# Two-layer window attention: alternating score matmuls, shared PSUM banks, and a plain fp32 output product

### What does this kernel compute?

```python
qkv = xw @ qkv_w + qkv_b                     # xw: windows of group_norm(x), (-1, 49, 128)
attn = einsum('whqd,whkd->whqk', q, k) * scale
attn = softmax(attn + mask_or_bias, axis=-1)
out = einsum('whqk,whkd->whqd', attn, v).reshape(-1, 49, 128)
out = out @ proj_w + proj_b
x = x + out                                  # done twice, A then B; all float32
```

### What was edited?

- The scores of a strip are one group of 16 matmuls that alternates between the two pairs of heads, that is between channels 0-63 and 64-127 of its operands and between the two banks; before, eight matmuls of one pair were followed by eight of the other.
- The values go to the first bank of the transposes, the output product and the statistics' column sums to the bank of the queries.
- The transposes of a strip move to the next step, behind the projections of keys and queries; the probabilities get two buffers; the transposes load 113 columns in place of 128.
- The output product is one plain fp32 product in place of three fp32r ones; ACT's high part and POOL's low part of the outputs are gone.
- DVE adds the table and takes the maxima of both pairs of heads in one instruction each, in a new order; ACT and POOL have a new order too. A step of DVE now takes the maxima, subtracts them, and sums the exponentials of the same strip.

The diff, cut to its core (blank lines left out):

```diff
-HP_ORDER = (1, 0)
...
-        v_bank, y_bank = score_banks[:, HP_ORDER[1], :], pt_banks[:, HP_ORDER[0], :]
-        stat_cols = k_bank[:, TOK:TOK + 2]
+        v_bank, y_bank = pt_banks[:, 0, :], q_bank
+        stat_cols = q_bank[:, TOK:TOK + 2]
...
-        probs = sb("probs", [128, HEADS, PAIRS, WPAD])
+        probs = [sb(f"probs{i}", [128, HEADS, PAIRS, WPAD]) for i in range(2)]
...
+        def heads_of(st, half):
+            return probs[st.n % 2][:, 2 * half:2 * half + 2]
...
             def step(u, before, prev, cur, nxt, after):
-                if after is not None and after.strip % STRIPS == 0:
-                    publish(after.stream, after.strip // STRIPS)
+                later = step_at(u + 3)
+                if later is not None and later.n > 0 and later.strip % STRIPS == 0:
+                    publish(later.stream, later.strip // STRIPS)
+                at_phase(cur, (SPREAD, PAD), statistics)
+                if after is not None:
+                    low_part(after)
                 if cur is not None:
                     normalise_probs(cur, 0)
                     normalise_probs(cur, 1)
-                if after is not None:
-                    low_part(after)
-                if prev is not None:
-                    pool.wait_ge(o_hi_done, prev.n + 1)
-                    nc.gpsimd.tensor_tensor(o_lo[:, :], o_t[:, :], o_hi[:, :].bitcast(F32), ALU.subtract)\
-                        .then_inc(o_lo_done, 1)
-                at_phase(cur, (SPREAD, PAD), statistics)
...
+            def exponentials(st, half):
+                at_least(act, shifted, st.n * 2 + half + 1)
+                at_least(act, pt_done, 2 * st.n - 2)
+                nc.scalar.activation(heads_of(st, half).rearrange("p h j k -> p j h k")[:, :, :, 0:N],
+                                     logits[:, half], ACT.Exp).then_inc(exp_done, 1)
...
+            def take_outputs(st, a):
+                at_least(act, o_done, st.n + 1)
+                at_least(act, y_done, st.n)
+                src = o_banks[:, a, 0:PAIRS * N].rearrange("p (w i j) -> p w i j", i=WS, j=WS)
+                dst = o_t[:, :].rearrange("p (i w a j) -> p w a i j", w=PAIRS, a=2, j=WS)[:, :, a]
+                nc.scalar.activation(dst, src, ACT.Identity, bias=b_qkv[st.stream][:, 2:3]).then_inc(o_copied, 1)
...
             def step(u, before, prev, cur, nxt, after):
+                if nxt is not None:
+                    copy_keys(nxt, 0)
+                    copy_queries(nxt)
                 if prev is not None:
                     copy_probs(prev, 0)
+                if after is not None:
+                    high_part(after)
+                if prev is not None:
                     copy_probs(prev, 1)
-                for half in range(2):
-                    if cur is not None:
-                        exponentials(cur, half)
-                    if nxt is not None:
-                        copy_keys(nxt, half)
                 if nxt is not None:
-                    at_least(act, q_done, nxt.n + 1)
-                    nc.scalar.activation(q_t[:, :], q_bank[:, 0:TOK], ACT.Identity, bias=b_q_scaled[nxt.stream][:, :],
-                                         scale=SCALE[nxt.stream]).then_inc(q_copied, 1)
-                if after is not None:
-                    at_least(act, norm_done, after.n + 1)
-                    nc.scalar.copy(xn_hi[:, :].rearrange("p (w q) -> p w q", q=N), windows_of(xn[after.parity]))\
-                        .then_inc(hi_done, 1)
+                    copy_keys(nxt, 1)
+                if cur is not None:
+                    exponentials(cur, 0)
+                    exponentials(cur, 1)
+                if prev is not None:
+                    take_outputs(prev, 0)
                 if nxt is not None:
-                    at_least(act, v_done, nxt.n + 1)
-                    nc.scalar.copy(v_sb[nxt.n % 3][:, :, :].rearrange("p b c -> p (b c)"), v_bank).then_inc(v_copied, 1)
+                    copy_values(nxt)
                 if prev is not None:
-                    at_least(act, o_done, prev.n + 1)
-                    at_least(act, o_lo_done, prev.n)
-                    for a in range(2):
-                        src = o_banks[:, a, 0:PAIRS * N].rearrange("p (w i j) -> p w i j", i=WS, j=WS)
-                        dst = o_t[:, :].rearrange("p (i w a j) -> p w a i j", w=PAIRS, a=2, j=WS)[:, :, a]
-                        nc.scalar.activation(dst, src, ACT.Identity, bias=b_qkv[prev.stream][:, 2:3])\
-                            .then_inc(o_copied, 1)
+                    take_outputs(prev, 1)
                 at_phase(cur, (MEAN, VAR), stat_copy(act), order="BA")
-                if prev is not None:
-                    at_least(act, o_copied, 2 * prev.n + 2)
-                    at_least(act, y_done, prev.n)
-                    nc.scalar.copy(o_hi[:, :], o_t[:, :]).then_inc(o_hi_done, 1)
...
-            def add_table(st, k):
-                hp = HP_ORDER[k]
-                at_least(dve, scores_done, st.n * 2 + k + 1)
-                scores = score_logits(hp)
+            def add_table(st):
+                at_least(dve, scores_done, st.n + 1)
                 if st.stream == "A":
                     last = int(st.strip % STRIPS == STRIPS - 1)
                     first = 0 if last else PAIRS - 1
-                    table = mask_tab[:, (last * PAIRS + first) * N:(last + 1) * PAIRS * N]
-                    table = bass.AP(table.tensor, table.offset, [table.ap[0], [N, PAIRS - first], [0, 2], [1, N]])
-                    nc.vector.tensor_tensor(scores[:, first:], scores[:, first:], table, ALU.add).then_inc(biased, 1)
+                    table = mask_tab[:, last, first * 2 * N:]
+                    table = bass.AP(table.tensor, table.offset, [table.ap[0], [0, 2], [1, (PAIRS - first) * 2 * N]])
+                    scores = pair_scores(slice(0, 2), first)
+                    nc.vector.tensor_tensor(scores, scores, table, ALU.add).then_inc(biased, 1)
                 else:
-                    if k == 0:
-                        at_least(dve, bias_in, (N + 1) * 16)
-                    table = bias_tab[:, 2 * hp * N:(2 * hp + 2) * N]
-                    table = bass.AP(table.tensor, table.offset, [table.ap[0], [0, PAIRS], [N, 2], [1, N]])
+                    if st.strip == 0:
+                        dve.wait_ge(bias_in, (N + 1) * 16)
+                    table = bass.AP(bias_tab, 0, [bias_tab[:, :].ap[0], [2 * N, 2], [0, PAIRS], [1, 2 * N]])
+                    scores = pair_scores(slice(0, 2)).rearrange("p b (j c) -> p b j c", c=2 * N)
                     nc.vector.tensor_tensor(scores, scores, table, ALU.add).then_inc(biased, 1)
-            def row_max(st, k):
-                hp = HP_ORDER[k]
-                at_least(dve, biased, st.n * 2 + k + 1)
-                nc.vector.tensor_reduce(neg_max[:, hp], score_logits(hp), AX.X, ALU.max, negate=True)\
-                    .then_inc(max_done, 1)
-            def subtract_max(st, k):
-                hp = HP_ORDER[k]
-                at_least(dve, max_done, st.n * 2 + k + 1)
-                top = neg_max[:, hp]
+            def row_max(st):
+                at_least(dve, biased, st.n + 1)
+                scores = pair_scores(slice(0, 2)).rearrange("p b (r k) -> p b r k", k=N)
+                nc.vector.tensor_reduce(neg_max[:, :, :, :].rearrange("p b j h -> p b (j h)"), scores,
+                                        AX.X, ALU.max, negate=True).then_inc(max_done, 1)
+            def subtract_max(st, half):
+                at_least(dve, max_done, st.n + 1)
+                top = neg_max[:, half]
                 top = bass.AP(top.tensor, top.offset, [top.ap[0], [2, PAIRS], [1, 2], [0, N]])
-                nc.vector.tensor_tensor(logits[:, hp], score_logits(hp), top, ALU.add).then_inc(shifted, 1)
+                nc.vector.tensor_tensor(logits[:, half], pair_scores(half).rearrange("p (j h k) -> p j h k", h=2, k=N),
+                                        top, ALU.add).then_inc(shifted, 1)
...
             def step(u, before, prev, cur, nxt, after):
-                if cur is not None:
-                    sum_probs(cur, 0)
                 if after is not None:
                     normalise(after)
                 if cur is not None:
-                    invert_sums(cur, 0)
-                    sum_probs(cur, 1)
-                    invert_sums(cur, 1)
+                    row_max(cur)
                 earlier = step_at(u - 3)
                 if earlier is not None and earlier.stream == "A":
                     x1_stats(earlier)
@@ -718,16 +715,19 @@
                         chunk_stats(c)
                 if cur is not None and cur.stream == "A" and cur.strip + STAT_LEAD < TOTAL:
                     chunk_stats(cur.strip + STAT_LEAD)
-                at_phase(cur, (CHAN,), lambda phase, s, image: channel_stats(s, image))
+                if cur is not None:
+                    subtract_max(cur, 0)
```

(159 more changed lines are left out.)

42 lines of the change are left out of this document (13 added, 29 removed).

### What did one profiled run look like?

The page is one execution under the profiler, slowest core; times in us unless marked ns, Lnnn a source line. Parts: engine busy times, 40 slices in busy tenths (PEclk is TensorE's granted clock), DMA queues, the critical chain, the costliest instruction groups (busy, mean ns, idle before and its releaser), DMA issues.

```text
span 806.7 us, 37043 instructions; the slowest of 8 cores (803.0 to 806.7 us)
## 1 busy us (share of the span) xinstructions
PE 782.6 (97%) x15568; PEld 702.3 (87%) x15568; DVE 715.4 (89%) x1738; ACT 715.5 (89%) x1570; POOL 489.9 (61%) x642
## 2 busy tenths in 40 slices
PE   4799999999999999999999999999999999999996
PEld 4689898898998898988888898888889899898994
DVE  4799999999999999999999999998988988988884
ACT  0499999999999999999999999999999999999995
POOL 1266576666765756656666666656666566666563
PEclk9699999999999999999999999999999999999997
DMA  7300110011111011111101111000000000000011
GB/s 219 91 4 3 46 51 25 23 44 44 29 44 44 27 40 38 45 33 45 40 31 45 34 33 48 24 13 23 23 12 24 23 14 22 24 33 32 34 42 42
DMA packets 22317, 30.42 MB, mean 38 GB/s; under 512 B 4823, under 2 KB 21128, under 8 KB 22152
## 3 DMA queue, kind: packets, MB, share of 16 engines
q1 hardware_dynamic: 21032, 27.65, 11.0%
q10 hardware_dynamic: 1120, 0.40, 0.2%
HBM read 15.16 MB, written 12.85 MB: 35 GB/s over the span
## 4 chain that ended last, share of the span: by engine, by line
PE 88%; DVE 4%; ACT 3%; issue 2%; DMA 2%; ACTq 0%; POOL 0%; SPq 0%; POOLq 0%; DVEq 0%
PE low_banks L768 24%; PE low_banks L792 16%; PE low_banks L781 14%; PE o_banks L807 10%; PE k_bank L758 3%; PE q_bank L758 3%; PE low_banks L820 3%; PE q_bank L761 3%; PE k_bank L761 3%; PE low_banks L821 3%; PE k_bank L759 3%; PE q_bank L759 3%; PE low_banks L822 3%; DMA ident<-in_ident 1%; ACT probs L498 1%
## 5 line engine op out<-in xcount | busy, mean ns | idle before, releaser
L454 POOL TENSOR_TENSOR probs<-probs,inv_sums 128x392 f32<-128x392 f32 x256 | 212.4, 852 | 230.8 <-DVE inv_sums L701 230.6
L768 PE MATMUL low_banks<-k_pair,q_t 64*49 64x98 f32 x4096 | 213.2, 251 | 1.0 <-ACT q_t L534 0.2
L768 PEld LDWEIGHTS low_banks<-k_pair,q_t 64*49 64x49 f32 x4096 | 182.5, 121 | 20.3 <-issue 2.5
L476 POOL TENSOR_TENSOR o_lo<-o_t,o_hi 128x392 fp32r<-128x392 f32 x128 | 132.0, 1031 | 54.3 <-ACT o_hi L556 54.3
L507 ACT COPY probs_t<-low_banks 128x392 f32<-128x392 f32 x256 | 112.1, 488 | 45.2 <-PE low_banks L781 45.2
L662 DVE TENSOR_TENSOR logits<-low_banks,neg_max 128x392 f32<-128x392 f32 x256 | 143.5, 561 | 4.4
L653 DVE TENSOR_REDUCE neg_max<-low_banks 128x8 f32<-128x392 f32 x256 | 143.4, 560 | 4.4
L498 ACT ACTIVATE probs<-logits 128x392 f32<-128x392 f32 x256 | 138.1, 540 | 6.0 <-DVE logits L662 4.5
L694 DVE TENSOR_REDUCE sums<-probs 128x8 f32<-128x392 f32 x256 | 138.8, 542 | 3.0
L781 PE MATMUL low_banks<-ident,probs 113*128 113x113 f32 x1024 | 127.8, 268 | 1.5 <-DVE y_t L678 1.4
L443 POOL TENSOR_TENSOR xn_lo<-xn,xn_hi 128x392 fp32r<-128x392 f32 x128 | 121.0, 945 | 12.1 <-ACT xn_hi L538 12.1
(11 more groups left out here) (108 smaller groups left out, 1304.1 us busy)
## 6 DMA issues: line engine op xcount, KB each, us to landing
out<-y_t SPq DMA_DIRECT2D x64, 196.0 KB, 2.1
xr<-in_x SPq DMA_DIRECT2D x56, 206.5 KB, 2.6
xr<-in_x SPq DMA_DIRECT2D x8, 295.0 KB, 2.9
bias_tab<-in_bias_rev SPq DMA_DIRECT2D x49, 0.8 KB
mask_tab<-in_mask SPq DMA_DIRECT2D x1, 196.0 KB, 5.9
w_qkv_B<-in_qkv_w_B SPq DMA_DIRECT2D x1, 192.0 KB, 6.2
w_qkv_A<-in_qkv_w_A ACTq DMA_DIRECT2D x1, 192.0 KB, 6.4
group_avg<-in_group ACTq DMA_DIRECT2D x1, 64.0 KB, 4.3
```

Source lines behind the costliest of these rows:

```text
L454: nc.gpsimd.tensor_tensor(heads, heads, inv, ALU.mult).then_inc(probs_done, 1)
L476: nc.gpsimd.tensor_tensor(o_lo[:, :], o_t[:, :], o_hi[:, :].bitcast(F32), ALU.subtract)\
L768: last = nc.tensor.matmul(score_banks[half * WPAD:half * WPAD + N, hp, j * 2 * N:(j + 1) * 2 * N], q_t[channels, win * N:(win + 1) * N], k ...
```

### How fast was the old version?

| | before |
|---|---|
| median of 3 runs | 807.95 us (807.77 to 808.79) |
| profiled execution, span of the slowest core | 806.7 us (cores 803.0 to 806.7) |
| PE busy | 782.6 us (97%) |
| ACT busy | 715.5 us (89%) |
| DVE busy | 715.4 us (89%) |
| POOL busy | 489.9 us (61%) |
| DMA, mean | 38 GB/s |
| granted TensorE clock, by core | 0.982 to 0.992 |

### Faster or slower?

The edit saved 6.3% of the run time.

The changed kernel takes 757.65 us (median) against 808.37 us before: ratio 0.9372, 95% interval 0.9356 to 0.9387, so 51 us faster. The prediction was 745 us with a range of 718 to 772.

The account below looks back on a forecast made before the run. TensorE was taken to bound the middle at 5.98 us a step; scores saving 0.65, output product losing 0.2 and transposes saving 0.05 gave about 5.45, raised to 5.5 for returning waits: 745 us, range 718 to 772.

Parts of the forecast that it names:

- TensorE bounds the step: Middle of the run: TensorE's pieces follow without a gap, 5.98 us a step, 128 steps making 765 of 808 us.
- The scores come to 0.83 to 1.1 us: Score matmuls on TensorE: alternated, three to four run at once instead of about two, saving 0.65 us per step from 1.60.
- The risk: opposite operand halves that write the same output half don't overlap, 950 us: Score matmuls: 13 units of 0.2 us instead of 8, 1.0 us more per step; chance of slower 0.07.
- The plain output product loses 0.2 us: Output product on TensorE: from three instructions of 0.18 us to two of 392 columns, 0.7 to 0.8 us.
- Narrower transposes save 0.05 us: Transposes on TensorE: narrower ones save perhaps 0.05 us per step.
- VectorE falls to about 5.3 us a step: VectorE: merging maxima and tables takes some 30 us off its 715, since a second instruction's fixed part goes.
- A step of 5.5 us, 745 us in all: Whole kernel: summed step about 5.45 us, taken as 5.5 because some waits return with three engines within 0.3 us.

### Why was the prediction right on the direction and the range, and 13 us too low?

The main cause of the gain is the score group on TensorE. Between its first matmul and the next group's it took 1.60 us of a step of 5.97 us, and it takes 0.87 us after the change. Two parts of the change do this together. First, the bank that the second pair of heads writes no longer holds the values, so that the second pair doesn't wait for their copy. Second, the two pairs use opposite halves of the operand partitions and write different banks, and in alternating order they run at the same time: eight matmuls of one pair alone start over 0.68 us, and sixteen alternated ones over 0.69 us. With the order by pairs put back into the changed kernel it took 791.55 us in place of 757.65, with a group of 1.25 us: 34 us of the gain are lost without the alternation. With the alternation alone put into the kernel before it took 888.48 us: it needs the freed bank. The operand halves and the banks change together in every run, so which of the two lets the pairs overlap is not shown. The Trainium skill ("TensorE: Matmul & The Clock Gate", Part 3, The mechanism) describes matmuls in different row groups of the array as running concurrently. The trace agrees: the second pair of heads adds less than 0.02 us to the 0.68 us of the first.

Point by point:

- **TensorE bounds the step.** Right for the kernel before. It was read from the chain of waits, which had no gap between groups of matmuls.
- **The scores come to 0.83 to 1.1 us, because alternating operand halves lets three to four instructions overlap.** Right in size (0.87 us), in part by luck. The old 1.60 us were read as pure work that alternation would shorten by 0.65 us. About 0.35 us of them were the second pair's late start behind the value copy, hidden in a merged row of 32 instructions. With pairs in order and the bank free the group takes 1.25 us, so the alternation itself is worth 0.38 us and the bank, which the sum had no term for, the rest.
- **The risk: opposite operand halves that write the same output half don't overlap, 950 us.** It did not come. The two matmuls of one window write the same output half; alternated, all their records start within 33 ns, and the next window's start 123 ns behind the first, as they do with one pair alone.
- **The plain output product loses 0.2 us.** The sign was right and the size too high. Put alone into the kernel before, it made the step 0.11 us longer and the time 820.34 us against 808.94.
- **Narrower transposes save 0.05 us.** Wrong: the transposes start 97 ns apart with 128 columns loaded and 99 ns apart with 113. Their group even got longer, 0.76 to 0.87 us in the changed kernel with pairs in order: the output product now follows them, and it starts 180 ns after the last transpose where the key projection started after 28. The values got shorter in exchange, 1.09 to 0.98 us: behind the attention matmuls their first two instructions started 213 ns apart, behind the output product 109 ns; the others are 112 ns apart in both.
- **VectorE falls to about 5.3 us a step.** This is the step that failed. Merging maxima and tables was to take some 30 us off VectorE's 715. Its row of maxima fell by 20 us and its rows of table additions by 23 (111.5 to 88.7), but such rows overlap their neighbours and don't add up: in the two runs in which the normalisation was kept out of GpSimd's way, VectorE was busy for 693.4 and 688.5 us, 22 and 27 us less than before. In the changed kernel it stayed at 711.4 us, since the normalisation went from 61.1 to 97.6 us. The new order puts it behind the inverse sums and the table addition, so that it meets GpSimd's product of the probabilities; in 54 of 128 steps it takes 1.13 us there where it takes 0.48 alone. So VectorE bound the first stage, where only stream A runs, at 5.96 us a step (there every step also has two statistics instructions), where TensorE's step had been 5.97, and much of the middle at 5.49, while TensorE would have allowed 5.40. The prediction had no term for an instruction that its new place makes longer. The Trainium skill ("SBUF — State Buffer", SBUF: two separate sides) states that VectorE, in its modes that use two ports, and GpSimd take turns on a shared pair of ports for a whole instruction. The trace agrees on the direction: every normalisation that took longer ended 0.22 us after GpSimd's instruction. That is less than the 0.48 us that it takes alone, so by these records it was not held back in full.
- **A step of 5.5 us, 745 us in all.** The mean step is 5.60 us. (The sum itself is a little off: 0.5 us from 5.98 leave 5.48, not 5.45.) With the normalisation moved out of GpSimd's way and ScalarE's cast moved with it, the kernel took 748.13 us, so 9.5 of the 13 us missing came back by those two moves. The other 3 or so are not explained by an experiment; three steps at each image boundary are longer than before, and moving the column sums of the statistics back to the keys' bank left the time at 759.72 us.

Moving only the normalisation cured the collision and gave nothing in all, 759.53 us: the first stage gained, but in the last one, where only stream B runs, ScalarE waited 0.75 us for the normalisation ahead of the exponentials, and VectorE 0.50 us for those. When three engines have over 5 us of work in a step of 5.4, the place of an instruction and the place of its reader have to be chosen together.

### What carries over to other kernels?

Let small matmuls that use half of the operand partitions alternate between the halves, each half with a bank of its own as here, and keep out of those banks whatever must be copied out first. Before calling a group of matmuls work, look at its start times inside: a merged row can hide a wait. When VectorE is near the bound, look for instructions that got longer on an unchanged shape: here the normalisation beside GpSimd's product did, the reductions beside the same product did not, and the profile counts the whole of it as busy.

### What was unexpected of the hardware?

- The normalisation, 128x392 fp32 from SBUF to SBUF on VectorE, took 477 ns beside no GpSimd product. Beside one it ended 0.22 us after GpSimd's, whenever it had started: 1.13 us (median) in 54 cases, about 0.52 us in most of the other 58, all of it counted as busy. The reduction of 128x392 elements from SBUF to SBUF was not stretched by the same product (0.51 us).
- Eight score matmuls of one operand half started 83 to 89 ns apart (123 ns for the first two), whether or not the output half changed between them. A second group of eight, on the other operand half and in another bank, ran beside them without changing that spacing.
- The same four value products took 1.09 us behind the attention matmuls and 0.98 us behind the output product; the difference lies in the first gap, 213 against 109 ns. Their bank changed too.
- A 784-element maximum took 962 ns against 560 for 392 elements, which would make about 160 ns of each instruction independent of its size (an estimate, if the rest grows in proportion).
